# Two expert tiles moved into the last attention step, the remainders of the last pairs spread over twelve tiles, routing in two groups, two PSUM banks for y

## The edit

- The matmuls of tiles 0 and 1 (`layer1`), their copies out of PSUM and the gate of tile 0 stand inside the last step; the PSUM banks of the tiles are arranged anew, so that the first two tiles use the banks of the scores, of q and k and of the inputs.
- Routing is done in two groups of eight batches. Group 0 runs wholly in the last step, where before it group 1 ran; the parts in the steps 5 and 6 are gone. The weights of chunk 0 are turned (`turn_weights(0)`) after the last step.
- The places of `behind_attention` move: on PE, pair 6 is projected at tile 1, pair 7 at tile 5, and the norms of the pairs 5, 6 and 7 are turned at tiles 2, 7 and 10, where they stood at 1, 5 and 9. On ACT and DVE they move likewise. `attn` has four slots for two.
- y alternates between two PSUM banks and is transposed in its own bank. `layer2` of a next chunk no longer waits until y of the last is copied.

```diff
 BF16_ONES = 1.0 + 0x3F80 / 2.0 ** 23
-ROUTED = slice(0, 4), slice(4, 8), slice(8, 16)
+ROUTED = slice(0, 8), slice(8, 16)
...
-        z1_bank = [score_banks[:, 0, :], score_banks[:, 1, :], qk_bank[:, :]]
-        z3_bank = [in_bank[:, :], prob_banks[:, 0, :], prob_banks[:, 1, :]]
-        y_bank, yt_bank = value_bank, out_bank
+
+        z1_bank = [score_banks[:, 0, :], qk_bank[:, :], prob_banks[:, 0, :]]
+        z3_bank = [score_banks[:, 1, :], in_bank[:, :], prob_banks[:, 1, :]]
+        y_bank = [value_bank, out_bank]
...
-        attn = sb("attn", [P, 2, D])
+        attn = sb("attn", [P, 4, D])
...
-            cut_x(LAST_STEP - 3)
+            cut_x(4)
+            scale2(5)
+            normalise2(5)
...
@@ -551,12 +554,13 @@
                                    ALU.subtract).then_inc(s_hid_lo, 1)
 
             def behind_attention(n):
-                for k, first in (5, 0), (6, 4), (7, 8):
+                for k, first in (6, 4), (7, 8):
                     if n == first:
                         scale2(k)
                     if n == first + 1:
                         normalise2(k)
-                    if n == first + 3:
+                for k, at in (5, 6), (6, 10), (7, 14):
+                    if n == at:
...
-                if j == 5:
+                if j == LAST_STEP:
                     route_exp(0)
-                if j == 7:
-                    copy_weights(0, qk_bank)
                 if pair_exists(j):
                     weights_hi(j)
                 if batch_exists(2 * j):
                     exp(2 * j, 1)
-                if j == 7:
-                    route_exp(1)
+                if j == LAST_STEP:
+                    copy_z3(0)
                 if pair_exists(j - 3):
                     copy_xn2_t(j - 3)
+                if j == LAST_STEP:
+                    copy_z3(1)
...
+            copy_weights(0, out_bank)
             act_e.activation(unused[:], half[:, 0:1], ACT.Silu)
             act_e.wait_ge(s_const, N_CONST)
             act_e.wait_ge(s_rest, 1)
...
+                act_e.activation(y_t[:], y_bank[c % 2][:, :], ACT.Copy, scale=tanh_g[:, 1:2]).then_inc(s_y_sb, 1)
 
             def behind_attention(n):
                 if n == 0:
+                    copy_values(15)
+                if n == 1:
                     copy_attn_t(6)
-                    copy_values(15)
-                for k, first in (5, 0), (6, 4), (7, 8):
-                    if n == first + 2:
+                if n == 5:
+                    copy_attn_t(7)
+                if n == 7:
+                    copy_weights(1, out_bank)
+                for k, first in (5, 3), (6, 8), (7, 11):
+                    if n == first:
                         copy_xn2_t(k)
-                    if n == first + 3:
+                    if n == first + 1:
                         copy_logits(k)
                         cut_x_hi(k)
-                if n == 4:
-                    copy_attn_t(7)
-                if n == 8:
-                    copy_weights(1, out_bank)
-                if n == 12:
-                    route_exp(2)
-                if n == 21:
-                    copy_weights(2, out_bank)
+                if n == 14:
+                    route_exp(1)
                 if n == 23:
-                    copy_weights(3, out_bank)
+                    copy_weights(2, value_bank)
+                if n == 25:
+                    copy_weights(3, value_bank)
 
             for n in range(ALL_TILES + 2):
-                if n < ALL_TILES:
+                behind_attention(n)
+                if 2 <= n < ALL_TILES:
                     copy_z3(n)
-                behind_attention(n)
                 if 1 <= n <= ALL_TILES:
                     silu(n - 1)
                 if 2 <= n:
                     cut_hi(n - 2)
                 c, m = tile_of(n)
-                if c and m == LAG - 1 and c < CHUNKS:
+                if c and m == LAG and c < CHUNKS:
                     copy_y(c - 1)
             copy_y(CHUNKS - 1)
...
-                need(dve, s_attn_t, b // 2)
-                dve.tensor_tensor(attn[:, b % 2].rearrange("p (g h d) -> p g h d", g=2, d=DK), t[:, :, :, 0:DK],
+                need(dve, s_attn_t, b // 2 - 1)
+                dve.tensor_tensor(attn[:, b % 4].rearrange("p (g h d) -> p g h d", g=2, d=DK), t[:, :, :, 0:DK],
...
-                if j == 5:
+                if j == LAST_STEP:
                     route(0, 0, 1)
-                if j == 6:
-                    route(0, 8, 14)
-                if j == 7:
-                    route(1, 0, 1)
...
-                if j == 6:
-                    route(0, 15, 22)
-                if j == 7:
-                    route(1, 2, 11)
+                if j == LAST_STEP:
+                    route(0, 2, 11)
+                    gate(0)
+                    route(0, 12, 22)
                 if batch_exists(2 * j + 3):
                     row_max(2 * j + 3, 0)
                 if j >= -1 and pair_exists(j + 3):
                     cut_qk1(j + 3)
-                if j == 5:
-                    route(0, 2, 7)
-                if j == 7:
-                    route(1, 12, 22)
                 if pair_exists(j - 2):
                     stats2(j - 2)
...
             divide(14)
-
...
+            gate(1)
...
-                dve.tensor_tensor(x1_c, yt_bank[:, :], x1_c, ALU.add).then_inc(s_result, 1)
+                dve.tensor_tensor(x1_c, y_bank[c % 2][:, :], x1_c, ALU.add).then_inc(s_result, 1)
 
             def behind_attention(n):
-                if n == 1:
-                    residual(6)
                 if n == 2:
                     divide(15)
+                    residual(6)
                 if n == 3:
                     stats2(6)
-                if n == 5:
+                if n == 6:
                     residual(7)
                 if n == 7:
                     stats2(7)
-                if n == 11:
-                    route(2, 0, 1)
-                if 13 <= n <= 19:
-                    route(2, 3 * (n - 13) + 2, 3 * (n - 13) + 4)
+                if n == 13:
+                    route(1, 0, 1)
+                if 15 <= n <= 21:
+                    route(1, 3 * (n - 15) + 2, 3 * (n - 15) + 4)
 
             for n in range(ALL_TILES + 1):
-                if n < ALL_TILES:
+                behind_attention(n)
+                c, m = tile_of(n)
+                if c and c < CHUNKS and m == LAG + 3:
+                    finish(c - 1)
+                if 2 <= n < ALL_TILES:
                     gate(n)
                 if n:
                     weigh(n - 1)
-                behind_attention(n)
-                c, m = tile_of(n)
-                if c and c < CHUNKS and m == LAG + 2:
-                    finish(c - 1)
             for n in range(ALL_TILES - LATE_TILES, ALL_TILES):
                 late_lo(n)
             finish(CHUNKS - 1)
...
-                    t = pe.transpose(out_bank[:, i * P:(i + 1) * P], attn[:, i, :], ident_sb[:])
+                    t = pe.transpose(out_bank[:, i * P:(i + 1) * P], attn[:, 2 * (k % 2) + i, :], ident_sb[:])
...
-                pe.wait_ge(s_route, ROUTE_STEPS * (1, 2, 3, 3)[c])
...
+            def layer1(n):
+                c, m = tile_of(n)
+                cols_m, tok = slice(m * P, (m + 1) * P), slice(c * CHUNK, (c + 1) * CHUNK)
+                k = n % Z_RING
+                if m == 0:
+                    pe.wait_ge(s_xlo, 2 * c + 2)
+                if c == 0:
+
+                    pe.wait_ge(s_wlo, -(-(m + 1) * P // WSLICE))
+                if n == 0:
+                    pe.wait_ge(s_max, 2 * B)
+                if n == 1:
+                    pe.wait_ge(s_rest1, 2 * PAIRS)
+                    pe.wait_ge(s_c_t_sb, B)
+                    pe.wait_ge(s_v_sb, B)
+                if n == 2:
+                    pe.wait_ge(s_exp, 2 * B)
+                if m == TILES - 1:
+                    pe.wait_ge(s_z, n - Z_RING + 1)
+                    w, o, done = 0, z1_bank[k], s_z3
+                    pe.matmul(o, we_hi[:, w, cols_m], x_hi[:, tok], start=True, stop=False)
+                    pe.matmul(o, we_hi[:, w, cols_m], x_lo[:, tok], start=False, stop=False)
+                    pe.matmul(o, we_lo[:, w, cols_m], x_hi[:, tok], start=False, stop=True).then_inc(done, 1)
+                    return
+                for w, o, done, read in ((1, z3_bank[k], s_z3, s_z3_sb), (0, z1_bank[k], s_z1, s_z)):
+                    need(pe, read, n - Z_RING + 1)
+                    pe.matmul(o, we_hi[:, w, cols_m], x_hi[:, tok], start=True, stop=False)
+                    pe.matmul(o, we_hi[:, w, cols_m], x_lo[:, tok], start=False, stop=False)
+                    pe.matmul(o, we_lo[:, w, cols_m], x_hi[:, tok], start=False, stop=True).then_inc(done, 1)
 
...
+                if j == LAST_STEP:
+                    layer1(0)
                 if pair_exists(j - 3):
                     turn_xn2(j - 3)
+                if j == LAST_STEP:
+                    layer1(1)
```

(93 more changed lines are left out.)

2 lines of the change are left out of this document (removed).

## What the kernel has to compute

```python
def layernorm(x, eps=1e-05):
    return (x - x.mean(-1)) / sqrt(x.var(-1) + eps)

def xattn(query, ctx, mask, w_q, b_q, w_k, b_k, w_v, b_v, w_out, b_out):   # 16 heads of 8
    q = split_heads(query @ w_q.T + b_q)
    k = split_heads(ctx @ w_k.T + b_k)
    v = split_heads(ctx @ w_v.T + b_v)
    scores = einsum('bhqd,bhkd->bhqk', q, k) / sqrt(8)
    scores = where(mask == 0, -1e9, scores)
    out = einsum('bhqk,bhkd->bhqd', softmax(scores), v)
    return merge_heads(out) @ w_out.T + b_out

def expert(x, w1, b1, w3, b3, w2, b2):                                     # 176 hidden
    return silu((x @ w1 + b1) * (x @ w3 + b3)) @ w2 + b2

def ffn(x):                                                                # 8 experts, 2 picked per token
    scores = softmax(x @ gate_w.T)
    _, idx = top_k(scores + gate_b, 2)
    rw = scores at idx, 0 elsewhere
    y = sum over e of rw[:, e] * expert_e(x)
    return y + shared_expert(x)

x = x + tanh(g_xattn) * xattn(layernorm(x), ctx, mask)      # x, ctx: (16, 128, 128) float32
x = x + tanh(g_ffn) * ffn(layernorm(x))
```

## Where the time went without the edit

| | before |
|---|---|
| median of 3 runs | 281.31 us |
| lowest and highest | 280.01, 281.53 us |
| profiled execution: its time, its span | 282.19 us, 280.3 us |
| PE busy | 226.1 us, 81% |
| DVE busy | 198.5 us, 71% |
| POOL busy | 171.2 us, 61% |
| ACT busy | 167.5 us, 60% |

### Profiler output for the unedited kernel

One profiled execution on the slowest core, in us unless ns is written; L12 is line 12 of the kernel. 1 busy time (PEld: TensorE's weight loads), 2 busy tenths in 40 slices (PEclk: granted clock), 3 DMA queues, 4 the chain that ended last, 5 costly groups with the idle time before them and its releaser, 6 DMA issues.

```text
span 280.3 us, 5820 instructions
## 1 busy us (share of the span) xinstructions
PE 226.1 (81%) x2024; PEld 159.6 (57%) x2024; DVE 198.5 (71%) x388; ACT 167.5 (60%) x317; POOL 171.2 (61%) x193
## 2 busy tenths in 40 slices
PE   0638798877698987987676995987999999999963
PEld 0323455554475654655454774765778788878831
DVE  6465759887488879767547254489967899889970
ACT  2211264736276654566647264887679888888860
POOL 5884468766497663656429446464548776768640
PEclk9985569999799999899979699997999999999985
DMA  7187747373745635005213122203343234324301
GB/s 228 33 221 223 207 136 202 115 201 107 205 125 149 179 109 134 4 4 103 52 42 112 53 62 77 77 3 111 93 157 96 75 123 149 108 77 116 112 1 39
DMA packets 28662, 30.98 MB, mean 111 GB/s; under 512 B 4344, under 2 KB 20984, under 8 KB 28632
## 3 DMA queue, kind: packets, MB, share of 16 engines
q1 hardware_dynamic: 26848, 29.60, 36.3%
q10 hardware_dynamic: 760, 0.79, 1.1%
q0 software_dynamic: 1024, 0.21, 0.5%
HBM read 25.07 MB, written 4.26 MB: 105 GB/s over the span
## 4 chain that ended last, share of the span: by engine, by line
POOL 29%; PE 21%; issue 19%; DMA 9%; DVE 9%; SPq 9%; ACT 2%; POOLq 1%; DVEq 0%; ACTq 0%
POOL hid_lo L550 21%; DMA parts_scratch<-qk_parts 6%; SPq L359 4%; DVE neg_max L812 3%; POOL xn L483 2%; PE score_banks L1067 2%; PE score_banks L1091 2%; SPq L364 2%; DMA xin<-xc 1%; PE bank L1127 1%; DMA stack<-parts_scratch 1%; DVE stack L770 1%; PE bank L1266 1%; PE prob_banks L1067 1%; POOL stack L501 1%
## 5 line engine op out<-in xcount | busy, mean ns | idle before, releaser
L550 POOL TENSOR_TENSOR hid_lo<-xin,hid_hi 128x512 fp32r<-128x512 f32 x50 | 72.8, 1464 | 48.1 <-ACT hid_hi L725 46.7
L991 DVE SCALAR_TENSOR_TENSOR xin<-act,ecols_sb,weight_rows 128x512 f32<-128x512 f32 x44 | 47.9, 1088 | 9.8 <-POOL hid_lo L550 5.4
L812 DVE TENSOR_REDUCE neg_max<-score_banks 128x8 f32<-128x1024 f32 x32 | 39.0, 1218 | 16.7 <-PE score_banks L1091 16.6
L501 POOL DMA_DIRECT2D stack<-max_t x32 | 19.7, 616 | 31.8 <-ACT max_t L595 31.8
L602 ACT ACTIVATE probs<-prob_banks 128x1024 f32<-128x1024 f32 x32 | 32.4, 1013 | 10.4 <-PE prob_banks L1104 10.4
L725 ACT ACTIVATE hid_hi<-xin 128x512 fp32r<-128x512 f32 x52 | 32.5, 624 | 9.5 <-DVE xin L991 9.5
L975 DVE SCALAR_TENSOR_TENSOR stack<-score_banks,ecols_sb,stack 128x512 f32<-128x512 f32 (+1 forms) x35 | 26.1, 746 | 16.7 <-ACT stack L713 8.6
L713 ACT ACTIVATE stack<-prob_banks,ecols_sb 128x512 f32<-128x512 f32 x32 | 21.8, 682 | 16.6 <-PE prob_banks L1250 16.5
L720 ACT ACTIVATE act<-stack 128x512 f32<-128x512 f32 x48 | 30.0, 625 | 1.6 <-ACT weight_t L644 1.2
L1260 PE MATMUL bank<-hid_hi,we_hi 128*128 128x512 f32 x52 | 22.4, 431 | 4.0 <-ACT y_t L730 2.6
L1266 PE MATMUL bank<-hid_lo,we_hi 128*128 128x512 f32 x52 | 22.0, 423 | 2.0 <-POOL hid_lo L550 1.7
(11 more groups left out here) (142 smaller groups left out, 579.2 us busy)
## 6 DMA issues: line engine op xcount, KB each, us to landing
weight_rows<-routing_scratch SPq DMA_DIRECT2D x16, 256.0 KB, 3.3
parts_scratch<-qk_parts SPq DMA_DIRECT2D x7, 384.0 KB, 4.9
stack<-parts_scratch SPq DMA_DIRECT2D x14, 192.0 KB
we_in<-experts SPq DMA_DIRECT2D x7, 312.0 KB, 4.7
xin<-xc SPq DMA_DIRECT2D x8, 256.0 KB, 3.5
mask_in<-mk SPq DMA_DIRECT2D x8, 256.0 KB, 3.4
stack<-parts_scratch SPq DMA_DIRECT2D x14, 128.0 KB
weight_rows<-routing_scratch SPq DMA_DIRECT2D x8, 224.0 KB, 3.0
```

The costliest lines, as they stand in the source:

```text
L550: pool.tensor_tensor(hid_lo[:, n % HID_RING], hid[:, n % HID_SLOTS], hid_hi[:, n % HID_RING], ALU.subtract).then_inc(s_hid_lo, 1)
L812: dve.tensor_reduce(neg_max[:, b % 2, :, 0, G * h:G * h + G], score_banks[:, :, :].rearrange("p g (h k) -> p g h k", h=G), AX.X, ALU.max, ...
L991: dve.scalar_tensor_tensor(hid[:, k], act_of(n), ecols_sb[:, 2, m:m + 1], rows_m, ALU.add, ALU.mult).then_inc(s_hid, 1)
```

## Forecast, written ahead of the run

PE was taken as the bound from the first expert tile on, once attention's remainders are gone. Terms -5.3 - 2 - 1.5 - 1 + 2, about -7.8, with 1.5 given back: -6.3 us, so 275 us, range 270 to 280.

## Timing with the edit

Run time went down by 4.2%.

| | before | changed |
|---|---|---|
| median | 280.66 us of 4 | 271.22 us of 4 |
| lowest and highest | 278.46, 281.53 us | 267.29, 275.17 us |
| profiled execution: its time, its span | 282.19, 280.3 us | 272.72, 270.9 us |

The ratio of the comparison is 0.958, 95% interval 0.945 to 0.970; a second timing, beside other runs of the kernel before, gave 0.963 (0.957 to 0.970). The ratios compare the faster executions of each kernel alone (here 267.29 and 269.72 us of the changed one), so they are not the ratios of the medians. The change is worth 9.4 us by the medians and 11.8 us by the ratio. It was clearly faster, as forecast, and by more than forecast.

What follows compares the result with a forecast made beforehand.

Steps and rivals of the forecast that it cites:

- held by the remainders: First ten tiles: PE, meant to be the bound, stands before transposes of normalised pairs for 1.9, 2.3 and 3.0 us.
- the waits before the turns of pairs 6 and 7: PE's waits of 2.3 and 3.0 us in the first ten tiles; moving the turns later should mostly remove them, -5.3 us.
- the moved places: Turns of pairs 6 and 7 put later in the tile order: -5.3 us of waits and -2 us of low clock.
- half of an estimated 4 us of low clock: Matmuls after PE's gaps in the first ten tiles run slowly, an estimated 4 us; perhaps half goes, -2 us.
- count of nineteen slow matmuls: First ten tiles: some nineteen matmuls at 0.63 us for 0.39, each starting about 0.2 us later, an estimated 4 us.
- the late weights of chunk 0: After the whole routing, weights are turned, stored and broadcast; first weighing some 3 us later, holding pair 6's residual: +2 us.
- The way to a slower kernel: Late weights start all tiles 6 us later and POOL can't catch up: about 284 us; chance of slower 0.08.
- tiles 0 and 1 in the last step and to less routing in steps 5 and 6: Early tiles fill holes of PE in the last step; with less routing in steps 5 and 6, about -1 us.
- the second bank for y: Takes away most of PE's 2.6 us of waits for copies of y, say -1.5 us.
- new waits: Waits that may arise at the moved places; 1.5 us of the gain given back for them.

## Review

### Why the change was faster, and by more than forecast

The main cause is where the remainders of the last pairs stand in PE's order. PE works in order, and in the kernel before it came to the transposes of the normalised pairs 6 and 7 while POOL and DVE were still at them: it stood 2.3 and 3.0 us there, though at the first of them all that the next second-layer matmuls needed had been ready for 1.9 us (the low half of tile 1 was done at 152.64 us, PE went on at 154.57). Behind some such gaps the matmuls ran at the low clock, 0.63 us each for 0.39. With those places alone put back in the changed kernel, the gain was gone (ratio to the kernel before 1.005, interval 0.995 to 1.015, against 0.958 for the whole change). With those places changed in the kernel before, and beside them PSUM bank numbers and the place of one exponential on ACT, it took 266.61 us against 282.46, less than the whole change timed beside it, 269.96 us. The Trainium skill says in "PSUM — Partial Sum Buffer", section "Engine vs sequencer instructions", that matmuls start and complete in program order; the trace agrees: no matmul of tile 6 started in the 2.3 us before the turn of pair 6, which stood ahead of it in the kernel before.

Point by point, as the prediction put it:

- It said that in the first ten tiles PE is held by the remainders and not by its work. Right: between the start of the last step and tile 21 PE was idle for 15.8 of 79.45 us before, and the change made this stretch 10.2 us shorter, while the attention ahead of it (104.56 and 104.04 us) was not.
- It let the waits before the turns of pairs 6 and 7 go, 5.3 us. Right: in the changed kernel 0.2 us is left of them.
- It gave the moved places 7.3 us in all: these 5.3 us, and half of an estimated 4 us of low clock. This is the step that failed most. With the places put back in the changed kernel the stretch grew by 11.8 us: 5.1 us for the two waits, 3.9 us of PE's busy time at the low clock for the 2 us charged, 1.7 us because PE then comes to the turn of pair 5 sooner and stands longer for the residual of pair 6 (3.8 us for 2.1), and about 1 us of small waits; the last two the sum put at nothing.
- Its count of nineteen slow matmuls is right for the first ten tiles, but seven more follow in the same stretch, behind a wait of 1.8 us for the copy of y: 26, each starting 0.2 us later, are 5.2 us. Seven were left in this stretch of the changed kernel and none with the places alone, where PE's busy time was 57.35 us for 63.67. The granted clock moves between two levels, 0.63 and 0.39 us a matmul; "TensorE: Matmul & The Clock Gate" of the Trainium skill, section "What's actually happening", names them as 1.2 and 2.4 GHz, set by how busy the engine has been, and the trace agrees: matmuls that follow each other without a gap start 0.43 us apart after a wait and 0.23 us apart later. But not every gap cost clock: behind the 3.0 us before the turn of pair 7 no matmul was slow in the kernel before, and six were with the places put back.
- It left PE's wait of 2.3 us ahead of the values of batch 15 out of its sum. In the changed kernel 1.6 us of other waits stand in its place; with the places alone 0.8 us of it was left. This goes with one exponential that the change moved forward on ACT.
- It charged 2 us for the late weights of chunk 0. Right in mechanism, too small. DVE stood 5.05 us before the first weighing, the residual of pair 6 stood behind it, PE 2.1 us behind that, and one tile ran at the low clock. The residual came 18.66 us behind the start of the last step, and 15.05 us with the places alone. With routing in three groups again, so that the weights are stored in time, the stretch was 5.7 us shorter (0.8 of it work that moved ahead of the stretch), and the kernel took 263.94 us (ratio 0.943, interval 0.934 to 0.951). This part of the change is a loss. The way to a slower kernel that the prediction named begins here; it was too strong in letting all tiles slip with the weights.
- It gave about 1 us to tiles 0 and 1 in the last step and to less routing in steps 5 and 6. The tiles gained nothing: they did fill holes of PE, but the step grew from 7.7 to 9.2 us, and the first weighing started 17.5 us behind its beginning with the tiles in it and with them back. With them back the stretch was 1.2 us shorter, all of it low clock that didn't occur. For the routing the runs tell nothing: the attention took 97.0 to 104.0 us in five profiles with two groups and 100.4 to 105.2 us in three with three groups.
- It gave 1.5 us to the second bank for y. Wrong: PE's wait for the copy of y did vanish, but with one bank put back the kernel took 266.10 us (ratio 0.950, interval 0.941 to 0.960), no slower than the whole change. Behind tile 21 the wait moved to POOL's low halves: at full clock they cost PE 3.0 us with two banks and 0.5 with one, where the copies of y cost 1.8. The experts' stretch was 64.75 us with one bank and 66.12 with two.
- It held 1.5 us back for new waits. They came at the turned weights, 1.4 us, and at the projection of pair 6, 1.5 us; with three groups 0.3 us of them was left, so they too are a price of the late weights.

Of the forecast of 275 us, 270 to 280, the measured median of 271.22 us is still inside; by the ratio of 0.958 to the 281.31 us that it started from, the time is 269.4 us, just below. The gain was 9.4 us by the medians and 11.8 us by the ratio, for 6.3 us forecast. Kernels that were all run link the two ends of the stretch from the last step to tile 21: 79.45 us before, 64.33 with the places (and the ACT order) changed, 63.64 with the early tiles and the second bank as well, 69.29 with two routing groups on top, which is the whole change. So -15.1, -0.7 and +5.7 make -10.2 us. That the forecast came as near as it did is in part luck, as two errors went against each other: the places were worth far more than it gave them, and the late weights cost more than it charged.

### What to carry to other kernels

On an engine that works in order, put an instruction whose operand comes from a slow chain of other engines as many units of ready work later as the chain is long; one or two tiles were enough here, and the gap is often paid twice, once as idle time and once as low clock after it. Before starting work earlier, look at what the next engine in its chain waits for: two tiles moved ahead into the last step were worth nothing while their weights still went through DRAM. Take a compound change apart by putting back one part at a time: here one of four parts made more than the whole gain, and one of the others gave back over a third of it.

### What the hardware showed beyond that

The attention up to batch 14 is nearly the same code in all kernels, and its last 97 to 105 us differ by 8 us between profiled executions. With tiles 0 and 1 put back, and with the places alone:

```profile
20.00:117.02 97.02, 83.51 (x1314) 52.38 (x1318) 74.41 (x163) 54.05 (x114) 66.37 (x89) 1.00 0.55 156
```

```profile
20.00:125.20 105.20, 86.23 (x1330) 54.39 (x1334) 79.13 (x186) 54.45 (x115) 66.21 (x89) 0.87 0.52 144
```

It looks as if the clock decided, 1.00 and 0.87, but the changed kernel, profiled a second time, says otherwise:

```profile
20.00:119.30 99.30, 84.14 (x1314) 53.22 (x1318) 74.06 (x163) 53.98 (x114) 66.11 (x89) 0.88 0.55 153
```

The same code took 104.04 us at a granted clock of 0.97 the first time and 99.30 us at 0.88 the second. PE's busy time differs by 1.9 us between the two; the other 2.9 us are waiting, whose cause these runs don't tell. So the total of one execution of this kernel can't settle a difference of 2 to 3%, and the stages between marks can: in the two profiles of the changed kernel the stretch from the last step to tile 21 and the experts' stretch repeated to 0.3 us.
